# A transformer layer in 96 steps per row: an ordering wait for two loads, other step numbers for the end of attention, and idle products at two more places

## What was changed

SP waits for the spread reciprocals of row c before it issues the load of x for the residual. Since SP works in order, the load of `x_in`, which stands behind it, comes later too. Division goes from steps 14 and 15 to 10 and 11, projection from 19 and 24 to 16 and 20, and the statistics, centring and residuals that follow get other steps; the residuals are 4 steps apart. The computation of `w0` on DVE goes from step 20 to step 90 of iteration 1. In iteration 2, which handles the division and projection of row 0, PE makes four times `idle_work` (8 products) ahead of the first projection and of the first transposition for z.

```diff
-        DIVIDE_AT, PROJECT_AT = (14, 15), (19, 24)
-        Y_STATS_AT, Y_CENTER_AT = (23, 24, 27, 28), (30, 31, 32, 33)
-        X1_AT, X1_STATS_AT = (34, 40, 43, 44), (35, 41, 44, 45)
+        DIVIDE_AT, PROJECT_AT = (10, 11), (16, 20)
+        Y_STATS_AT, Y_CENTER_AT = (19, 20, 23, 24), (27, 28, 30, 31)
+        X1_AT, X1_STATS_AT = (32, 36, 40, 44), (33, 37, 41, 45)
...
                     if c is not None and step == 17:
+
+                        sp.wait_ge(s_rb, 32 * (c + 1))
+                        sp.sem_inc(s_seen, 1)
                         if past(c, 1):
                             sp.wait_ge(s_out, 32 * (c - 1))
                         sp.dma_start(x1[par][:, :, :], xv[c]).then_inc(s_res, 16)
...
-                    if not looped and i == 1 and step == 20:
+                    if not looped and i == 1 and step == 90:
                         w0_difference()
...
                                 idle_work(i, step)
+                    if not looped and i == 2 and step in (PROJECT_AT[0], Z_AT[0]):
+                        for n in range(4):
+                            idle_work(i, step)
                     if c is not None:
                         for n in range(2):
                             if own_step(i, step) == PROJECT_AT[n]:
```

## The computation

```python
# x: 16 rows (batch) x 512 tokens x 256 channels, float32; 16 heads of 16
x = x + attn(layernorm(x))
x = x + ffn(layernorm(x))

def attn(x):
    q, k, v = split_heads(x @ Wq + bq), split_heads(x @ Wk + bk), split_heads(x @ Wv + bv)
    att = softmax(where(causal, einsum('bhtd,bhsd->bhts', q, k) / sqrt(16), -inf))
    y = merge_heads(einsum('bhts,bhsd->bhtd', att, v)) @ Wo + bo
    return (y - mean(y)) * rsqrt(var(y) + 1e-5) * gamma + beta

def ffn(x):                         # k0, k1, k2 are booleans that stand for +1 and -1
    h = relu(s0 * (concat([x, -x]) @ pm(k0))) * 2      # 512 -> 1024
    h = relu(s1 * (h @ pm(k1))) * 2                    # 1024 -> 1024
    return s2 * (h @ pm(k2))                           # 1024 -> 256
```

## Where the time went without the edit

| what | value |
|---|---|
| time, median of 3 | 1381.28 us (1378.96 to 1383.31) |
| profiled execution | 1383.29 us, span 1381.6 us |
| granted PE clock, mean | 0.992 of full |
| PE busy | 1301.5 us (94%), 9946 products |
| DVE busy | 937.4 us (68%) |
| ACT busy | 736.8 us (53%) |
| POOL busy | 419.5 us (30%) |
| transfers | 92.89 MB, 67 GB/s on average |

### One profiled run, no edit

How to read it: one execution, slowest core, us unless ns; L and a number is a source line. 1 busy time by engine, 2 the same in 40 slices (tenths; PEclk the granted TensorE clock), 3 DMA queues, 4 the chain that set the end, 5 groups by cost and what they waited for, 6 DMA issues and landing times. The chain is left out here.

```text
span 1381.6 us, 27386 instructions
## 1 busy us (share of the span) xinstructions
PE 1301.5 (94%) x9946; PEld 644.7 (47%) x9946; DVE 937.4 (68%) x1813; ACT 736.8 (53%) x956; POOL 419.5 (30%) x688
## 2 busy tenths in 40 slices
PE   4897789999999999999999999999999999999998
PEld 2333344544545454454545445454544545444554
DVE  6975767767775876767677676768677685844362
ACT  2165355656566565646556564655656565554321
POOL 1322324233232423323242332423243232423110
PEclk9999899999999999999999999999999999999999
DMA  6213031220404022040312204040221203020200
GB/s 181 92 34 124 19 103 33 79 80 17 135 17 125 28 79 80 25 129 17 120 32 79 80 24 128 17 142 15 84 69 39 97 17 127 17 80 16 78 16 16
DMA packets 70358, 92.89 MB, mean 67 GB/s; under 512 B 11244, under 2 KB 41548, under 8 KB 70220
## 3 DMA queue, kind: packets, MB, share of 16 engines
q1 hardware_dynamic: 70220, 91.09, 20.6%
HBM read 36.97 MB, written 25.69 MB: 45 GB/s over the span
## 5 line engine op out<-in xcount | busy, mean ns | idle before, releaser
L588 ACT ACTIVATE probs<-psB,exp_scale 128x1024 f32<-128x1024 f32 x320 | 356.5, 1114 | 254.6 <-PE psB L1152 253.4
L1245 PE MATMUL psC<-h1h,w 128*128 128x512 f16 x992 | 378.8, 382 | 2.1 <-issue 2.1
L1245 PE MATMUL psC<-h1l,w 128*128 128x512 f16 x992 | 376.7, 380 | 0.0
L512 POOL TENSOR_SCALAR_AFFINE_SELECT probs<-probs 128x256 f32<-128x256 f32 (+1 forms) x448 | 200.4, 461 | 417.0 <-ACT probs L588 416.9
L520 POOL TENSOR_SCALAR_AFFINE_SELECT diag<-diag 128x1024 f32<-128x1024 f32 x104 | 113.9, 1095 | 326.9 <-ACT diag L596 326.9
L596 ACT ACTIVATE diag<-psA 128x1024 f32<-128x1024 f32 x104 | 106.6, 1025 | 98.9 <-PE psA L1075 98.3
L1174 PE MATMUL psV<-probs,vv 128*32 128x512 f32 (+3 forms) x2048 | 152.8, 439 | 6.8 <-POOL probs L512 5.6
L1245 PEld LDWEIGHTS psC<-h1h,w 128*128 128x128 f16 x992 | 96.8, 98 | 132.9 <-issue 48.5
L906 DVE SCALAR_TENSOR_TENSOR h1l<-psC,h1h 128x512 f16<-128x512 f32 x124 | 84.0, 687 | 88.0 <-ACT h1h L621 87.2
L1245 PEld LDWEIGHTS psC<-h1l,w 128*128 128x128 f16 x992 | 97.4, 98 | 87.0 <-issue 0.6
L906 DVE SCALAR_TENSOR_TENSOR h2l<-psC,h2h 128x512 f16<-128x512 f32 x124 | 84.9, 685 | 75.7 <-ACT h2h L621 75.7
(11 more groups left out here) (211 smaller groups left out, 1882.4 us busy)
## 6 DMA issues: line engine op xcount, KB each, us to landing
outs<-osum SPq DMA_DIRECT2D x64, 256.0 KB, 2.1
x_in<-in_L_attn_x SPq DMA_DIRECT2D x16, 512.0 KB, 9.7
qS<-qkh SPq DMA_DIRECT2D x32, 256.0 KB
kS<-qkh SPq DMA_DIRECT2D x32, 256.0 KB, 2.8
att<-outs SPq DMA_DIRECT2D x32, 256.0 KB
rsum<-recips SPq DMA_DIRECT2D x32, 256.0 KB
x<-in_L_attn_x SPq DMA_DIRECT2D x16, 512.0 KB, 9.1
out<-x SPq DMA_DIRECT2D x32, 256.0 KB, 2.2
```

Of the source, the lines that this page charges most:

```text
L512: last = pool.affine_select(out=d, in_=d, compare_op=ALU.is_ge, fill=0.0, base=0, pattern=[[0, d.shape[1]], [1, P]], channel_multiplier=-1)
L588: act.activation(probs[:, slot(par, u), :, :], psB[:, :, :], ACT.Exp, scale=exp_scale[:, 0:1]).then_inc(s_exp, 1)
L1245: done = pe.matmul(c_bank(c, m), w1[:, k, m * P:(m + 1) * P], h1[part][:, k, :], start=(k == 0 and part == 0), stop=(k == KF - 1 and part ...
```

## A guess before measuring

The prediction took PE to bound the kernel from about 190 us on (busy 361.78 of 370 us). About 6 us from row 0, 1 us from w0 and an even steady part made 1381.3 less 7, 1374 us, range 1366 to 1382.

## Measured

New time over old: 1.0038, so close to no change.

| | before | after |
|---|---|---|
| median of 13 runs each | 1380.01 us (1376.93 to 1383.31) | 1385.44 us (1382.66 to 1388.69) |
| profiled execution, span | 1381.6 us | 1383.4 us |
| granted PE clock, mean | 0.992 | 0.995 |

The ratio after to before is 1.0038, with a 95% interval of 1.0027 to 1.0048: the change makes the kernel slower by 0.4%, where 1374 us was forecast.

A forecast was written before the change was run, and what follows sets the result against it.

The forecast's parts named there:

- The steady part comes out even: Steady rows: no net change, as spread residuals may shorten the 11.7 us waits for score maxima and early division lengthen them.
- The rival that the forecast named: DVE stands at division each row; maxima delay PE 1 us in 16 rows; about 1390 us; slower by over 0.3%: 0.11.
- About 6 us of the 11 back: Row 0: of 11 us PE loses to waits and lower clock at first projection and z transposition, about 6 us regained.
- Another 1 us: Moving the w0 work on DVE out of busy steps may gain a further 1 us.
- some 3 us sooner: Row 0: the reciprocals should land some 3 us sooner without the two x loads beside them.

## Looking back

### Why the prediction was wrong

The forecast was 1374 us, 7 us faster; measured were 1385.44 us against 1380.01 us, 5.4 us slower. The main cause: PE now reaches both halves of the projection of each row before DVE has prepared them, and stands there. At the first half it waits for the division by the spread reciprocals, at the second for the bias addition that empties the tile of the first. With the projection two steps later and everything else of the change kept, the twelve steady iterations took 954.93 us instead of 964.54 us and the kernel 1373.59 us, 0.51% faster than before instead of 0.38% slower.

- **"The steady part comes out even" is the step that failed.** It rested on PE's waiting for the division only once, 1.3 us, in the steady part before, and it named only the score maxima as what might move. A wait that hardly occurs says that there was some slack, not how much. Before the change the first half of the division ended 0.4 to 1.2 us ahead of PE in eleven of twelve iterations and too late in one. The forecast priced the earlier division and left out that the projection moved too: PE was ready for it 2.6 us sooner (13.26 instead of 15.89 us after the start of the iteration followed through the traces), while division began 2.25 us sooner there. PE then waited in ten of twelve iterations, mostly 0.38 us, at most 1.10 us. The steady part became 5.8 us longer than before, and with the old step numbers and the rest of the change 3.8 us shorter: the step numbers cost 9.6 us there, 0.80 us for each iteration.
- **Sooner was not soon enough, for a second reason.** In seven of the twelve iterations the reciprocals had landed 0.7 to 1.2 us before PE came. But the first half of the division ran beside POOL's mask of the diagonal scores there, took 1.02 to 1.54 us instead of 0.69, and ended 0.54 us behind the mask however early it had begun. No run tries the division at this landing without that overlap; the traces alone show it.
- **The rival that the forecast named was half right.** It said that DVE would stand at the early division and that the score maxima behind it would hold up PE. DVE did stand there, 39.6 us over 16 rows instead of 14.7 us over 8. But PE's wait for the maxima stayed at 11.6 us (11.7 before), and with the projection moved back DVE stood even longer, 44.1 us, while the kernel became the faster one. What came too late from DVE was the division and, behind it, the bias addition, for which PE lost 0.30 us of the 0.76 us by which one iteration was longer than with half of the reciprocals spread.
- **"About 6 us of the 11 back" in row 0 came out in size:** the start, up to PE's third transposition of the score maxima, became 5.5 us shorter. How was only partly foreseen. With the old step numbers the start is just as short (190.64 us against 191.24 us), so the earlier division adds nothing that shows. Without the ordering wait alone it is 195.07 us, which would give that wait 3.8 of the 5.5 us; but it varies by some 3 us among the kernels that keep the wait. The idle products (1.9 us at each place, 1.7 forecast) kept the clock up ahead of the first transposition for z, but not at the first projection, where it averaged 0.57 over 4 us as before. They and the moved w0 work were not tried one by one.
- **"Another 1 us" from the w0 work was not seen.** The iteration that it was taken out of took 48.09 us instead of 47.86 us, with the granted clock at 0.97 instead of 1.00. With the projection two steps later, where the w0 work is moved as well and the clock was 1.00, it took 47.86 us, as before.
- **The reciprocals landing "some 3 us sooner" was too much.** Division began 2.25 us sooner in the iteration followed, and with the same step numbers the ordering wait is worth 1.75 us on average over twelve iterations. With only half of the reciprocals spread from row 1 on, and the projection left as early as in the change, the wait was gone in the twelve steady iterations and the kernel took 1373.23 us.

The Trainium skill, in "DMA: Bandwidth & Descriptors", section "Queues, rings and completion order", says that descriptors of one ring are consumed in order, but that one issued later may finish first. No run here shows one finishing first: in the kernel without the ordering wait, where the loads of x are issued behind the reciprocals, each landed 1.0 us or more after division had begun. What the runs show is that being issued first does not keep the earlier transfer's time: PE stood 30.1 us at the projection there instead of 9.9 us.

### What to carry to other kernels

Before a consumer is moved forward, measure its slack: the time at which its input is ready against the time at which the engine gets there, in a steady iteration, and compare how far each of the two moves. A wait total near zero is no slack. Ask also what else will run beside the input's last step at its new place. On an engine that is busy for 97% of the time, two waits of 0.3 to 0.5 us in a row are the whole loss, while an engine with spare time can stand for 2 us at the same transfer for nothing.

### What the runs showed of the hardware

A transfer issued just behind another slows it down, both ways. The changed kernel and the one without the ordering wait differ only in whether both loads of x are held back until the reciprocals have landed. With the wait, the median time from issue to landing of the load of x was 3.9 us instead of 9.2, that of `x_in` 4.5 us instead of 9.6, and division could begin 1.75 us sooner on average over twelve iterations. The spread of the reciprocals and the attention output, 1 MB from four transfers, stayed slow without the loads of x: issued 3.4 to 5.5 us after the iteration's start, with division possible at 12.56 us, they took 9.1 us from the first issue, and the 1 MB of x behind them 5.5 us (issued at 12.70 us, landed at 18.17 us). Why the spread is slower was not tried.

DVE's division and POOL's masks held each other up. In seven iterations of the changed kernel the first half of the division began 0.1 to 0.6 us behind the start of POOL's mask of the diagonal scores (1.09 us), took 1.02 to 1.54 us instead of 0.69, and ended 0.54 us behind the mask's end. In the two iterations in which the division began first, the mask took 1.60 and 1.50 us instead. What the two share was not tried.
